# Second feed-forward of a macaron block: routed blocks as three products of rounded parts, their weights' parts made during the first

## The chip, the cores and the metric

One core of a Trainium2 chip runs the whole program in one launch. The metric is the device time of that launch in microseconds (us); lower is better. TensorE does the matrix products, ScalarE (ACT) and VectorE (DVE) the elementwise work and the moves out of PSUM, GpSimd (POOL) the indirect DMAs, SyncE (SP) issues most other DMAs.

## The reference

The model is one macaron block on 8 x 512 tokens of width 256: half a feed-forward, attention, and half a feed-forward again. Both feed-forwards use the same weights. Each is a mixture of experts: one shared expert of hidden width 1024 that all tokens pass, and 16 routed experts of hidden width 256, of which each token takes two.

```
def _swiglu(x, w1, w2, w3):
    return silu(x @ w1) * (x @ w2) @ w3

def ffn(x):                                   # x: 4096 tokens of 256
    shared = _swiglu(x, shared_w1, shared_w2, shared_w3)
    scores = sigmoid(x @ router_w)
    top = top_k(scores + expert_bias, 2)      # two experts of a token
    gates = scores of those two, 0 elsewhere
    routed = sum over e of _swiglu(x, w1[e], w2[e], w3[e]) * gates[:, e]
    return shared + routed

x = x + 0.5 * ffn(layernorm(x))
x = x + attention(layernorm(x))               # 16 heads, causal
x = x + 0.5 * ffn(layernorm(x))
```

## The kernel before, in words

The program has four stages in order: a first norm, the first feed-forward (tag `f1_`, called with `fill=True`), attention, and the second feed-forward (tag `f2_`, `fill=False`). Both feed-forwards are the same function, `feed_forward`.

Inside it, 8 chunks of 512 tokens pass the shared expert. The matrix products of the shared expert are made of rounded parts: a float32 operand is split into a high part (rounded to the type `fp32r`, by a cast on ACT) and a low part (the rest, by a subtraction on DVE), and a product is the sum of high x high, high x low and low x high, three fast matmuls for one slow float32 matmul. `up` (L943) has the shared weights as the stationary operand and 512 columns moving; `down` (L959 and L963) has the hidden values stationary and 256 columns moving.

Five chunks (`BEHIND = NC - 3`) go ahead of the routed experts and three behind them. During the five, DVE works out the routing in small linked steps (`routing`), POOL scatters the tokens' rows to an array in DRAM that is sorted by expert (`rows_by_slot`), and SP loads all 16 experts' weights into SBUF (`load_expert`, three DMAs for each).

The routed part is a pipeline over 80 blocks of 128 rows (`NB` = 80), each block of one expert. `bexp_i` is a table in SBUF of the expert of each block. In step i, TensorE does, in this order:

- it reads the table entry of block i into a register (`expert`, L998) and multiplies the block's turned rows (`xsT`) with w1 and w2 of that expert, two float32 matmuls with 512 moving columns (L1007);
- it turns the hidden values of block i-1 (two transposes, L1015) and the rows of block i+1 (two transposes, L994);
- it reads the table entry of block i-2 and multiplies the turned hidden values of that block with w3, two float32 matmuls with 256 moving columns (L1028).

The address of the weights depends on the register, so each of these matmuls has an address worked out by TensorE's own queue (FUSED_REGOPS in the rows; "PEldq" marks what that queue does itself). ACT does silu (L647) and copies the turned rows out of PSUM (L654), DVE copies the turned hidden values (L894), multiplies (L897) and copies the output rows (L904), POOL scatters them to `outputs_by_choice` (L612), and SP fetches the rows of a block ahead (`fetch`, L491), into one of four buffers that comes free when the block four before has been turned. The pipeline is written by `steps`: 4 blocks written out, a loop on each engine of 6 turns of 12 blocks, and the rest written out.

`chunks_behind` then runs the last three chunks while the routed rows are combined.

## Time and profile before

| what | us |
|---|---|
| median of 3 runs (1680.19 to 1682.17) | 1680.98 |
| the profiled execution | 1678.15 |
| its span, first to last instruction | 1676.4 |
| TensorE busy in that span | 1545.0 |
| mean granted TensorE clock, share of full | 0.967 |

The profiled execution is 2.83 us under the median and lies 1.75 us over its own span. The profile tells for each engine what was busy when, what it waited for, and for TensorE the clock that was granted. The routed part of the first feed-forward lies at 262 to 509 us of the span, that of the second at 1323 to 1569 us.

### The profile page before, as it was taken

What the parts mean: (1) busy time and instruction counts of PE and PEld (TensorE: products, weight loads), DVE (VectorE), ACT (ScalarE), POOL (GpSimd) and SP (SyncE); (2) the same over time, 40 slices, a digit from 0 to 9 for tenths busy, and PEclk for the clock granted to TensorE, in tenths of its full rate; (3) what the DMA queues carried; (4) which work ended last, traced back from release to release, by engine and by line L of the source; (5) the groups of instructions that cost most, each with busy time, mean ns of one, the idle gap of its engine ahead of it and who ended that gap; (6) DMA issues with size and microseconds to landing.
All of it is one profiled execution on the core that took longest, in us unless ns stands there. A gap on an engine that the chain in (4) does not pass through costs nothing. (4 is left out here: it accounts for less than half of the span.)

```text
span 1676.4 us, 27697 instructions
## 1 busy us (share of the span) xinstructions
PE 1545.0 (92%) x8388; PEld 1134.7 (68%) x8389; DVE 889.7 (53%) x1848; ACT 582.3 (35%) x1110; POOL 586.9 (35%) x828
## 2 busy tenths in 40 slices
PE   6699999999999957999999998948999999999998
PEld 5588875666668855666666665537888666666787
DVE  5277633333335746676677665416765333333466
ACT  1332222222222323665665554514222222222232
POOL 3328821333330014464455343402585033333100
PEclk9999999999999987999999999968999999999999
DMA  7587842222227433445545344133396222222661
GB/s 239 199 280 268 311 135 63 88 88 85 87 76 254 151 102 98 94 117 134 132 114 143 100 119 109 53 114 135 128 335 214 76 89 87 85 86 86 206 202 51
DMA packets 176953, 231.89 MB, mean 138 GB/s; under 512 B 20163, under 2 KB 136387, under 8 KB 176851
## 3 DMA queue, kind: packets, MB, share of 16 engines
q1 hardware_dynamic: 157746, 173.94, 34.7%
q0 software_dynamic: 19104, 56.64, 9.5%
q8 instruction: 57, 0.93, 0.2%
q14 instruction: 46, 0.37, 0.1%
HBM read 117.47 MB, written 83.10 MB: 120 GB/s over the span
## 5 line engine op out<-in xcount | busy, mean ns | idle before, releaser
L943 PE MATMUL f_bank<-f_xparts,f_sw 128*128 128x512 f32 x1536 | 381.6, 398 | 23.6 <-DVE f_sw L881 21.5
L943 PEld LDWEIGHTS f_bank<-f_xparts,f_sw 128*128 128x128 f32 x1536 | 285.6, 192 | 81.3 <-issue 25.8
L1007 PE MATMUL f_bank<-f_ew,f_hid 128*128 x640 | 304.3, 598 | 3.5 <-ACT f_hid L654 3.5
L612 POOL DMA_INDIRECT outputs_by_choice<-f_xq,f_home x160 | 153.8, 961 | 426.3 <-DVE f_xq L904 403.6
L1571 DVE TENSOR_REDUCE at_mx<-at_ps 128x1 f32<-128x384 f32 (+3 forms) x352 | 215.2, 633 | 136.7 <-PE at_ps L1711 136.0
L1484 ACT ACTIVATE at_pT<-at_ps 128x512 f32<-128x512 f32 (+1 forms) x352 | 194.4, 559 | 87.5 <-PE at_ps L1727 78.3
L1401 POOL TENSOR_SCALAR_AFFINE_SELECT at_pT<-at_pT 128x128 f32<-128x128 f32 (+2 forms) x352 | 124.8, 362 | 243.6 <-ACT at_pT L1484 239.7
L894 DVE COPY f_hid<-f_bank 128x256 f32<-128x256 f32 x160 | 67.9, 424 | 242.8 <-PE f_bank L1015 241.3
L1727 PE MATMUL at_ps<-at_qT,at_kT 98*128 98x256 f32 (+3 forms) x512 | 174.1, 393 | 17.5 <-DMA at_qT<-at_mT 15.4
L647 ACT ACTIVATE f_sil<-f_bank 128x256 f32<-128x256 f32 x160 | 61.5, 384 | 353.7 <-PE f_bank L1007 349.2
L1007 PEld LDWEIGHTS f_bank<-f_ew,f_hid 128*128 128x128 f32 x640 | 114.7, 190 | 98.3 <-issue 89.8
L580 POOL DMA_INDIRECT rows_by_slot<-f_xq,slot x128 | 140.7, 1099 | 110.1 <-issue 69.8
L1028 PE MATMUL f_bank<-f_ew,f_hid 128*128 x640 | 164.9, 380 | 1.1 <-DVE f_hid L894 1.1
L636 ACT CAST f_hparts<-f_hid 128x512 fp32r<-128x512 f32 x128 | 79.3, 620 | 244.7 <-DVE f_hid L833 233.3
L833 DVE TENSOR_TENSOR f_hid<-f_sil,f_bank 128x512 f32<-128x512 f32 x128 | 87.8, 686 | 126.4 <-PE f_bank L943 82.1
L1707 PE MATMUL at_ps<-at_kT,at_qT 96*128 96x512 f32 (+2 forms) x384 | 147.7, 401 | 7.7 <-DMA at_qT<-at_loT 6.2
L959 PEld LDWEIGHTS f_bank<-f_sw,f_hparts 128*128 128x128 f32 x1024 | 138.5, 190 | 23.3 <-ACT f_hparts L636 7.2
L959 PE MATMUL f_bank<-f_sw,f_hparts 128*128 128x256 f32 x1024 | 144.4, 284 | 9.1 <-ACT f_hparts L636 4.4
L835 DVE TENSOR_TENSOR f_hparts<-f_hid,f_hparts 128x512 fp32r<-128x512 f32 x128 | 92.1, 719 | 87.8 <-ACT f_hparts L636 77.5
L634 ACT ACTIVATE f_sil<-f_bank 128x512 f32<-128x512 f32 x128 | 76.5, 597 | 152.5 <-PE f_bank L943 125.9
L1028 PEld LDWEIGHTS f_bank<-f_ew,f_hid 128*128 128x128 f32 x640 | 109.1, 190 | 10.4 <-issue 2.2
L1727 PEld LDWEIGHTS at_ps<-at_qT,at_kT 98*128 98x128 f32 x512 | 90.3, 202 | 23.0 <-DMA at_qT<-at_mT 16.8
(161 smaller groups left out, 1904.4 us busy)
## 6 DMA issues: line engine op xcount, KB each, us to landing
f_ew<-in_L_ffn_routed_w_dram SPq DMA_DIRECT2D x96, 256.0 KB
f_rawx<-rows_by_slot SPq DMA_DIRECT2D x160, 128.0 KB, 1.9
f_ew<-outputs_by_choice SPq DMA_DIRECT2D x16, 1024.0 KB, 7.3
rows_by_slot<-zero POOLq DMA_DIRECT2D x10, 1024.0 KB, 18.2
f_rawx<-xn_turned SPq DMA_DIRECT2D x16, 512.0 KB
f_xq<-xn_rows POOLq DMA_DIRECT2D x32, 256.0 KB
at_qT<-at_hiT SPq DMA_DIRECT2D x64, 128.0 KB, 3.0
at_kT<-at_hiT SPq DMA_DIRECT2D x128, 64.0 KB, 3.0
```

The costliest lines, as they stand in the source:

```text
L580: nc.gpsimd.indirect_dma_start(dram.xs, bass.IndirectOffsetOnAxis(ap=g.slot[:, at:at + 1], axis=0), xq[:, h % 4, t, :], None).then_inc(sca ...
L612: nc.gpsimd.indirect_dma_start(dram.yk, bass.IndirectOffsetOnAxis(ap=home[:, i:i + 1], axis=0), yr[:, i % 4, :], None).then_inc(y_st[i % 4 ...
L835: v.tensor_tensor(hparts[:, j % 2, 1], hid[:, j % 2], hparts[:, j % 2, 0], ALU.subtract).then_inc(h_lo, 1)
L943: ins = pe.matmul(ps[j % 2][:, :], sw12[:, wp, k, w, j * P:(j + 1) * P], xparts[:, u, xp, k, :], start=(i == 0), stop=(i == 3 * KD - 1))
L959: pe.matmul(psO[t], hparts[:, j % 2, 0, t * P:(t + 1) * P], sw3[:, wp, j, :], start=(j == 0 and wp == 0 and t % 2 == 0), stop=False, skip_ ...
L1007: ins = pe.matmul(rUp[r % 2][:, :], xsT[:, r % 2, k * P:(k + 1) * P], w12[:, bass.ds(e * (KD * 2 * RH) + k * 2 * RH, 2 * RH)], start=(k == ...
L1028: ins = pe.matmul(rY[r % 2][:, 0:z.D], hrT[:, r % 2, k * P:(k + 1) * P], w3[:, bass.ds(e * (KR * z.D) + k * z.D, z.D)], start=(k == 0), st ...
L1401: p.affine_select(out=own, in_=own, compare_op=ALU.is_ge, fill=0.0, base=0, pattern=[[0, heads], [1, P]], channel_multiplier=-1).then_inc( ...
L1484: s_.activation(pT[:, i % SLOTS, 0:w], ps2[i % RING2][:, 0:w], ACT.Exp).then_inc(ex_done, 1)
L1571: v.tensor_reduce(own, ps1[i % RING1][:, 0:heads * w].rearrange("p (j a x) -> p j a x", a=min(heads, 2), x=w), AX.X, ALU.max).then_inc(mx_ ...
L1707: pe.matmul(ps[:, j * w:(j + each) * w], qT[0:ROWS, G % KEEP, (h + j) // 2, qi * P:w], kT[0:ROWS, G % KEEP, h + j:h + j + each, 0:w], star ...
L1727: ins = pe.matmul(ps[:, j * w:(j + 1) * w], kT[0:LAST_ROWS, G % KEEP, h + j, ki * P:(ki + 1) * P], qT[0:LAST_ROWS, G % KEEP, (h + j) // 2, ...
```

## The change

`exact = not fill` parts the two feed-forwards, which have run the same code before.

In the first (`exact` false) the routed blocks stay float32 products. Beside them the weights' parts are made: for each expert, in the four blocks of its turn, ACT casts three pieces of 512 columns into the high half of a staging buffer, DVE subtracts them into the low half, and SP stores the 1.5 MB of both halves to DRAM (`wparts`). There are two staging buffers, and SP waits for a store before it hands its buffer back (`part_free`).

In the second (`exact` true) SP loads the high parts of all experts where it loaded the weights (one DMA of 768 KB for an expert, not three of 256 KB), and the low parts during the routed blocks into a ring of four. A routed product is three `fp32r` products: six matmuls of 512 columns and six of 256 columns for a block where there were two and two. The row blocks and the hidden values are split by a cast on ACT and a subtraction on DVE, where there was one copy each. TensorE's steps are written out for all 80 blocks, with no loop. The table entries of a block are two now, the expert (read as before; the place of its high part is worked out from it) and the place of its low part; both are read a block ahead, between the matmuls of the block before. The table of places costs seven more small operations on DVE in the routing of chunk 1 (`block_experts`). The fetch of rows moves from SP's queue to ACT's. Of the order in a step, the turning of block i+1 now comes first.

The loop of the first feed-forward has 7 turns of 8 blocks now, with 8 blocks before it and 18 steps after it written out.

The diff, cut to its core:

```diff
+    W12, W3 = KD * 2 * RH, KR * z.D
+    EW, RING = W12 + W3, 4
+    PIECE = EW // 3
+    exact = not fill
...
+        if exact:
+            whi = m.over("whi", [P, E * EW], F32R)
+        ewf = m.sb("ew", [P, E * EW])[:]
...
             def load_expert(e):
+                if exact:
+                    sp.dma_start(whi[:, e * EW:(e + 1) * EW].bitcast(F32), dram.wparts[e * P:(e + 1) * P, 0:EW]
+                                 ).then_inc(ew_in, 16)
+                    return
...
+            if exact:
+                sp.wait_ge(h_lo, BEHIND * z.JS - 1)
+                load_low(0)
+                sp.wait_ge(b_done, BEHIND * z.JS)
+                load_low(1)
+                sp.wait_ge(sh_st[1 - last % 2], 16 * (BEHIND // 2))
+                load_low(2)
+                low_in(0)
+                store(last, last % 2)
...
+                for e in range(RING, E):
+                    end = sp.value_load(ends_i[0:1, e - RING:e - RING + 1], min_val=1, max_val=NB)
+                    sp.wait_ge(dn_done, end)
+                    load_low(e)
+                    low_in(e)
+            else:
...
+                def step(q, r, has, u):
+                    if has(-4):
+                        fetch(q + 1, r)
+                    e = parted(q)
+                    if r == 3 and e is not None:
+                        if not isinstance(e, int) or e > 0:
+                            sp.wait_ge(part_st, e * 16)
+                            sp.sem_inc(part_free, 1)
+                        sp.wait_ge(lo_made, e * 3 + 3)
+                        sp.sem_inc(g.held, 1)
+                        sp.dma_start(dram.wparts[bass.ds(e * P, P), :], stage[:, u]...).then_inc(part_st, 16)
...
         ACT, second feed-forward
+            def step_exact(q, r, has, u):
+                i = q * 4 + r
+                if has(-1):
+                    high_x(i + 1, (r + 1) % 2)
+                if has(-4):
+                    nc.scalar.dma_start(xs[:, r], dram.xs[...]).then_inc(xs_ld[r], 16)
+                if has(0):
+                    act.wait_ge(rup_done, i + 3)
+                    nc.scalar.activation(silr[:, r % 2, :], rUp[r % 2][:, 0:RH], ACT.Silu).then_inc(rs_done, 1)
+                if has(1):
+                    act.wait_ge(th_done, i)
+                    nc.scalar.copy(hrP[:, (r - 1) % 2, 0], rTh[:, 0:KR * P]).then_inc(hT_hi, 1)
...
         TensorE, second feed-forward
+            at = {}
+            if exact:
+                at[0] = [expert(0)]
+                at[0] += [at[0][0] * EW, place(0)]
+
+            def step_exact(q, r, has, u):
+                i = q * 4 + r
+                if has(-1):
+                    turn_x((i + 1) // 4, (i + 1) % 4)
+                if has(0):
+                    e, hi_at, lo_at = at[i]
+                    pe.wait_ge(xT_lo, i + 1)
+                    pe.wait_ge(rh_done, i + 1)
+                    n = 0
+                    for xp, w, base in ((0, whi, hi_at), (1, whi, hi_at), (0, ring, lo_at)):
+                        if w is ring:
+                            pe.wait_ge(lo_ready, e + 1)
+                        for k in range(KD):
+                            ins = pe.matmul(rUp[r % 2][:, :], xsP[:, r % 2, xp, k * P:(k + 1) * P],
+                                            w[:, bass.ds(base + k * 2 * RH, 2 * RH)], ...)
+                            n += 1
+                            if n == 2 and has(-1):
+                                at[i + 1] = [expert(i + 1)]
+                                at[i + 1].append(at[i + 1][0] * EW)
+                            if n == 4 and has(-1):
+                                at[i + 1].append(place(i + 1))
+                    ins.then_inc(rup_done, 1)
...
+                if has(2):
+                    pe.wait_ge(hT_lo, i - 1)
+                    pe.wait_ge(y_done, i - 1)
+                    n = 0
+                    for hp, w, base in ((0, whi, at[i - 2][1]), (1, whi, at[i - 2][1]), (0, ring, at[i - 2][2])):
+                        for k in range(KR):
+                            ins = pe.matmul(rY[r % 2][:, 0:z.D], hrP[:, r % 2, hp, k * P:(k + 1) * P],
+                                            w[:, bass.ds(base + W12 + k * z.D, z.D)], ...)
...
             turn_x(0, 0)
-            steps(pe, step)
+            if exact:
+                steps(pe, step_exact, True)
```

## Rows read from the trace of the kernel before

**Rows 1.** The page, first section: busy time, share, instructions of the engines.

```profile
PE 1545.0 (92%) x8388; PEld 1134.7 (68%) x8389; DVE 889.7 (53%) x1848; ACT 582.3 (35%) x1110; POOL 586.9 (35%) x828
```

**Rows 2.** Stretches inside the second and first routed parts: length, busy by engine, clock, DMA share, GB/s.

```profile
1340.00:1560.00 220.00, 220.00 (x875) 135.77 (x874) 85.38 (x218) 55.26 (x146) 70.18 (x73) 1.00 0.27 85
275.00:500.00 225.00, 225.00 (x895) 138.63 (x893) 87.71 (x224) 56.59 (x150) 71.42 (x75) 1.00 0.27 85
```

**Rows 3.** Timeline of one block, second routed part, TensorE: start, length, line, operation, how many.

```profile
1402.69 1.88 PE L1007 MATMUL f_bank<-f_ew,f_hid 128*128 x4
...
1404.40 0.38 PE L1015 MATMUL f_bank<-ident,f_sil 128*128 128x128 f32 x2
...
1404.84 1.03 PE L1028 MATMUL f_bank<-f_ew,f_hid 128*128 x4
...
1405.71 1.88 PE L1007 MATMUL f_bank<-f_ew,f_hid 128*128 x4
```

**Rows 4.** Timeline of TensorE in the shared expert of the second feed-forward, products of parts.

```profile
1303.20 2.91 PE L943 MATMUL f_bank<-f_xparts,f_sw 128*128 128x512 f32 x12
1305.95 1.12 PE L959 MATMUL f_bank<-f_sw,f_hparts 128*128 128x256 f32 x8
...
1307.38 0.86 PE L943 MATMUL f_bank<-f_xparts,f_sw 128*128 128x512 f32 x3
```

**Rows 5.** TensorE's queue in that block, by line: ns min/median/max, first and last start.

```profile
L1007 PEldq FUSED_REGOPS  x3: 46/46/46, 1402.4 to 1405.5; - x3
...
L998 PEldq TENSOR_LOAD <-f_bexp_i x1: 308/308/308, 1403.0 to 1403.0; - x1
L998 PEldq FUSED_REGOPS  x1: 151/151/151, 1403.3 to 1403.3; - x1
...
L1026 PEldq EVENT_SEMAPHORE  x1: 51/51/51, 1403.6 to 1403.6; - x1
...
L1028 PEldq FUSED_REGOPS  x2: 46/46/46, 1403.7 to 1403.8; - x2
...
L1005 PEldq EVENT_SEMAPHORE  x1: 51/51/51, 1404.8 to 1404.8; - x1
```

**Rows 6.** Addresses worked out by DVE's queue in the first norm, by line.

```profile
L195 DVEq FUSED_REGOPS  x8: 57/57/57, 21.7 to 32.3; - x8
...
L183 DVEq FUSED_REGOPS  x16: 57/57/93, 17.0 to 34.8; - x16
```

**Rows 7.** Groups of ACT and DVE in 1340 to 1560: busy us, mean ns, idle before.

```profile
L647 ACT ACTIVATE f_sil<-f_bank 128x256 f32<-128x256 f32 x73 | 28.0, 384 | 160.5 <-PE f_bank L1007 158.3 <-issue 2.2
...
L897 DVE TENSOR_TENSOR f_sil<-f_sil,f_bank 128x256 f32<-128x256 f32 x73 | 29.9, 410 | 0.0
```

**Rows 8.** Timeline at the start of the second routed part.

```profile
1323.18 0.44 PE L994 MATMUL f_bank<-ident,f_rawx 128*128 128x128 f32 x2 [1.34 <-DVE f_xr L799]
...
1324.18 1.98 PE L1007 MATMUL f_bank<-f_ew,f_hid 128*128 x4 [0.55 <-ACT f_hid L654]
```

**Rows 9.** Timeline in chunk 1 of the second feed-forward, where the table is made.

```profile
1193.22 0.35 DVE L785 CAST f_bexp_i<-f_bexp 1x80 int32<-1x80 f32 x1
...
1195.01 1.00 PEld L959 LDWEIGHTS f_bank<-f_sw,f_hparts 128*128 128x128 f32 x8 [0.28 <-issue]
```

**Rows 10.** Split operations of 512 columns on DVE in the shared expert, 1200 to 1320.

```profile
L835 DVE TENSOR_TENSOR f_hparts<-f_hid,f_hparts 128x512 fp32r<-128x512 f32 x27 | 18.8, 696 | 18.5 <-ACT f_hparts L636 14.4 <-issue 4.1
```

**Rows 11.** DMA: a stretch of loads alone, and the page's line of the fetch (KB, us to landing).

```profile
1580.00:1590.00 10.00, 10.00 (x62) 8.95 (x61) 6.08 (x10) 3.76 (x6) 0.00 (x0) 1.00 1.09 355
...
f_rawx<-rows_by_slot SPq DMA_DIRECT2D x160, 128.0 KB, 1.9
```

**Rows 12.** Stretches after idle TensorE: in attention, and the start of each routed part.

```profile
924.00:928.00 4.00, 4.00 (x23) 1.50 (x25) 1.71 (x3) 1.69 (x4) 0.88 (x3) 0.57 0.56 131
255.00:275.00 20.00, 16.77 (x68) 10.19 (x67) 5.14 (x12) 3.93 (x10) 0.68 (x1) 0.91 0.17 52
1321.00:1325.00 4.00, 2.11 (x12) 1.33 (x11) 1.42 (x4) 0.37 (x1) 0.00 (x0) 1.00 0.21 73
```

More of the change, by code:

```diff
@@ L54, in ps, with over @@
         return self.ctx.enter_context(self.nc.psum_tensor(self.tag + name, shape, dt))
+    def over(self, name, shape, dt=F32):
+        with self.nc.sbuf_tensor(self.tag + name, shape, dt) as at:
+            return at
     def sem(self, name):
@@ L423, in feed_forward, with steps, parted @@
         PARTS, INVERT_AT = NT * TOPK // QN, 13
[L425 to L436 removed]
+        def steps(eng, body, unrolled=False):
+            Q = 2 + (E - 2 if not unrolled else 0)
+            assert E % 2 == 0 and E + 2 < NB // 4
+            for n in range(8):
+                body(n // 4, n % 4, lambda lag, n=n: 0 <= n - lag < NB, n // 4 % 2)
+            if not unrolled:
+                with eng.Fori(0, (E - 2) // 2) as turn:
+                    for part in range(2):
+                        for r in range(4):
+                            body(turn * 2 + (part + 2), r, lambda lag: True, part)
+            for n in range(Q * 4, LAST + 1):
+                body(n // 4, n % 4, lambda lag, n=n: 0 <= n - lag < NB, n // 4 % 2)
+        def parted(q):
+            return q - 1 if not isinstance(q, int) or 1 <= q <= E else None
         def chunks_before(eng, body):
@@ L511, in _ @@
                 fetch(0, r)
-            store(BEHIND - 1, (BEHIND - 1) % 2)
-            with sp.Fori(0, NB // 4 - 1) as q:
-                for r in range(4):
-                    fetch(q + 1, r)
+            last = BEHIND - 1
+            if exact:
[7 more added lines that the diff above has]
+                store(last, last % 2)
+                low_in(1)
+                low_in(2)
+                sp.wait_ge(sh_st[last % 2], 16 * (last // 2 + 1))
+                sp.wait_ge(h_lo, BEHIND * z.JS)
+                load_low(3)
+                low_in(3)
+                for e in range(RING, E):
[4 more added lines that the diff above has]
+            else:
+                store(last, last % 2)
+                sp.sem_inc(part_free, 1)
[6 more added lines that the diff above has]
+                            sp.wait_ge(part_st, e * 16)
+                            sp.sem_inc(part_free, 1)
+                        sp.wait_ge(lo_made, e * 3 + 3)
+                        sp.sem_inc(g.held, 1)
+                        sp.dma_start(dram.wparts[bass.ds(e * P, P), :], stage[:, u].bitcast(F32).rearrange("p h n -> p (h n)")
+                                     ).then_inc(part_st, 16)
+                steps(sp, step)
+                sp.wait_ge(part_st, 16 * E)
+                sp.sem_inc(part_free, 1)
             sp.wait_ge(tx_done, NB + 4)
@@ L641, in _, with step @@
             act.sem_inc(xT_ev, 1)
-            def step(q, r, has):
+            def step(q, r, has, u):
                 i = q * 4 + r
@@ L654, in evacuate @@
                 nc.scalar.copy(xsT[:, s, :], rTx[:, 0:KD * P]).then_inc(xT_ev, 1)
-            evacuate(0, 0)
-            steps(act, step)
+            if exact:
+                high_x(0, 0)
+                steps(act, step_exact)
+            else:
+                evacuate(0, 0)
+                steps(act, step)
+                act.wait_ge(part_free, E + 1)
             chunks_behind(act, chunk)
@@ L885, in _, with step @@
             dve.sem_inc(rh_done, 2)
-            dve.sem_inc(hT_ev, 1)
+            if not exact:
+                dve.sem_inc(hT_ev, 1)
             dve.sem_inc(y_done, 2)
             dve.sem_inc(y_free, 4)
-            def step(q, r, has):
+            def step(q, r, has, u):
                 i = q * 4 + r
-                if has(1):
+                if has(1) and not exact:
                     dve.wait_ge(th_done, i)
                     v.tensor_copy(hrT[:, (r - 1) % 2, :], rTh[:, 0:KR * P]).then_inc(hT_ev, 1)
+                if has(-1) and exact:
+                    low_rows(i + 1, (r + 1) % 2)
                 if has(0):
@@ L991, in turn_x @@
                 pe.wait_ge(xs_ld[r], q * 16 + 16)
-                pe.wait_ge(xT_ev, i + 1)
+                if not exact:
+                    pe.wait_ge(xT_ev, i + 1)
+                elif i > 0:
+                    pe.wait_ge(xT_lo, i)
                 for k in range(KD):
@@ L1001, in step @@
+            def step(q, r, has, u):
                 i = q * 4 + r
@@ L1033, in _ @@
             turn_x(0, 0)
-            steps(pe, step)
+            if exact:
+                steps(pe, step_exact, True)
+                pe.wait_ge(xT_lo, NB)
+                pe.wait_ge(hT_lo, NB)
+            else:
+                steps(pe, step)
+                pe.wait_ge(xT_ev, NB + 1)
+                pe.wait_ge(hT_ev, NB + 1)
             pe.wait_ge(rh_done, NB + 2)
-            pe.wait_ge(xT_ev, NB + 1)
-            pe.wait_ge(hT_ev, NB + 1)
             pe.wait_ge(y_done, NB + 2)
```

142 lines of the change are left out of this document (108 added, 34 removed).

## The prediction

> **What bounds the kernel now.** I read first the page's busy times, for the engine that carries the span: TensorE, 1545.0 of 1676.4 us, with no other engine near it [rows 1]. That is a mean over four stages, so next the stretches inside the two routed parts, the only stages that the change touches at length: there TensorE is busy for 220.0 of 220 us and 225.0 of 225 us at full clock (2.4 GHz), DVE for 39%, ACT for 25%, and the DMA moves 85 GB/s [rows 2]. So a routed block lasts as long as its work on TensorE. The timeline of one block gives that work by parts: up from 1402.69 to 1404.40 is 1.71 us, four transposes to 1404.84 are 0.44, down to 1405.71 is 0.87, in all 3.02 us a block [rows 3]; 80 blocks are 242 us in each feed-forward. Third I read what TensorE's own queue does beside the array, since the change adds most there: in each block it works out four addresses and makes two table reads.
>
> **The array's work after.** The products of parts have the shapes of the shared expert's, so their price is in the same trace: twelve matmuls of 512 columns take 1303.20 to 1305.95, 0.229 us each, and twelve of 256 columns 1305.95 to 1307.38, 0.119 us each [rows 4]. A new block has six of each and the same four transposes: 1.37 + 0.71 + 0.44 = 2.53 us, against 3.02. If the array stayed the bound, 80 x 0.49 = 39 us would be gained.
>
> **TensorE's queue after.** This is the term that I take to decide. In the block shown, the queue works out the first up address at 1402.4, and at 1404.8 it has reached the wait ahead of the next block's up (L1005); the next first address comes at 1405.5, after a wait [rows 5]. So its pass takes 2.4 us, and about 2.45 with the last wait's own step, of 3.02: hidden today, with some 0.55 us to spare. Its parts: a table read starts at 1403.0 and the next item of the queue (the wait at L1026) at 1403.6, 0.65 us with the 308 ns of the load, the 151 ns after it and what lies between; a wait or an address takes about 0.1 us (1403.6, 1403.7, 1403.8), and the four loads and matmuls that belong to an address pass within that time [rows 5].
>
> The new block keeps two table reads (expert and place, 1.3 us) and the waits, drops two items of loop arithmetic since the steps are written out (-0.2), and adds a register for the wait on the low parts (+0.1), eight more loads and matmuls (+0.05) and addresses. There are twelve address-dependent matmuls, but only eight different addresses: x high and x low use the same two places of `whi`. Whether an address worked out once is used twice is shown in the first norm: its loop has 16 dynamic slices at L183 and 16 at L195, half of the latter equal to earlier ones, and L195 has only eight address operations [rows 6]. So I count eight, four more than now: +0.4. The pass becomes 2.45 - 0.2 + 0.1 + 0.05 + 0.4 = **2.80 us**, longer than the array's 2.53. Reading the table a block ahead takes away the wait for the value at its use, but not the 0.65 us that the queue spends on each read; the matmuls behind it in the order can't be issued meanwhile. The bounds of this term: 2.53 from below (the array) and 3.2 from above (twelve addresses, +0.4). I take 2.80, since rows 5 and 6 price each of its items. Gain: 80 x (3.02 - 2.80) = **-17.6 us**.
>
> The Trainium skill speaks for the lower end: "Advanced Engine Details and Errata", section "Sequencer and Instruction Queues", says that other engine instructions can be read and queued while a control instruction executes. By that the two matmuls behind a table read, whose addresses are known by then, would pass it, and the block would come near the array's time; no row here shows a matmul that is independent of a table read ahead of it and passes it.
>
> **What else hangs on a block.** ACT has silu and two casts of 256 columns, 3 x 0.38 = 1.15 us, and the issue of the fetch; DVE four operations, 4 x 0.41 = 1.64 us [rows 7]; both are under 2.5. The splits lengthen two chains. Rows of block i+1: turned at the start of step i, cast and subtracted 0.9 us later, needed a whole block later. Hidden values: turned after up, split after silu and the product of the block, needed after the next up, nearly 2.8 us later. So both cost nothing while a block lasts over about 2 us; if that cover fails, each 0.1 us late is 8 us in all. The fetch, moved to ACT's queue, is issued about two and a half blocks before its use (7 us) and lands in 1.9 us [rows 11], so the low parts' 768 KB beside it (2.2 us at the 355 GB/s of rows 11) are covered; on ACT only the silu stands behind it, which waits for up anyway. SP's new waits hold back only low loads, three experts ahead.
>
> **Once in the second feed-forward.** (a) Start: today 1.0 us lies between the first transposes and the first up [rows 8]; two table reads now come ahead (+1.3) and a subtraction into the chain (+0.5): +1.8. (b) DVE: seven more linked operations on one row. The last one there takes 0.35 us with its link 0.39, and the product, cast and weight load behind it come 0.28 us late already [rows 9], so there is no cover: seven at 0.2 to 0.39, I take 0.27, +1.9. (c) The tail of the pipeline has the split in its last chain twice: +0.8, of which I count 0.5. (d) Clock: in attention idle time was followed by a stretch at 0.57, and of the two routed parts that begin alike one began with a fall (0.91 over its 20 us), the other without (1.00) [rows 12]. The fall cost 0.09 x 20 = 1.8 us; with a longer idle start I count one such as half likely: +0.9. The bounds for (a) to (d) together are 3 and 8 us; sum +5.1.
>
> **The first feed-forward.** Its blocks stay at 3.02 us. The pieces are beside: ACT's cast after its copy, with over 1.5 us until the next silu; DVE's subtraction, 0.70 us [rows 10], between the output copy and the turned values, where it idles longer. SP waits for the last subtraction of an expert before it stores, and the fetch for the next group of four is queued behind that wait and the store: it comes 2 to 3 us later, then 1.5 MB pass ahead of it (4.5 us at 355 GB/s) and it lands 1.9 us after: about 9 us of the 12 that four blocks last. Covered by 2 to 3 us; POOL's scatters share the DMA engines but have four buffers. I count +0.5; bounds 0 and, if each of 16 stores makes the fetch 1 us late, +16.
>
> **Sum.** -17.6 + 5.1 + 0.5 = -12.0 us on the profiled execution's 1678.15: 1666.2. The median lies 2.8 above that execution, which gives 1669.0; between the two, **1668**.
>
> **Rivals.**
> (A) My forecast, the queue bounds the block at 2.7 to 2.9 us: 1660 to 1677. Chance 0.48.
> (B) The array bounds the block: matmuls pass the table reads, or the reads are cheaper in written-out code. -39 + 5.6 = -33.6: 1645 to 1647; with a little queue time left up to 1656. For it speaks that the array is the bound today; against it the sum of rows 5. The rule named above would give this. Chance 0.22.
> (C) The other side: the queue's pass is over 3.08 us, and the second feed-forward gets slower. That is the same mechanism with twelve addresses instead of eight or with a dearer wait on a register: 3.2 us a block is 80 x 0.18 = +14.4, with the once-only costs +20: 1698 to 1701. The point from which it decides is 3.02 - 5.6 / 80 = 2.95 us a block. Against it rows 6; for it, that the queue has only 0.55 us to spare and the change adds seven or more items. Chance 0.17.
> (D) The first feed-forward pays: a fetch behind each 1.5 MB store comes late, +8 to +16 on (A): 1676 to 1685. Chance 0.10.
> The clock is a last one: the Trainium skill, "TensorE: Matmul & The Clock Gate", section "A second HAM failure mode: psum-queue depth-cycling", tells of matmul groups with small gaps whose clock swings between the levels. A block with gaps that ran at 1.2 GHz would have 2 x 2.53 = 5.1 us of array work, and at half of the blocks the total would be some 1760. In this trace the falls stand behind idle starts [rows 12], and the routed parts ran at full clock throughout [rows 2]. Chance 0.03.
>
> **How the numbers follow.** Predicted: (A), 1668. Range 1645 to 1692: it holds (A), (D) and most of (B), and reaches towards (C), of which it leaves out the most. Faster or slower than no change by over 0.2%, about what a measurement of this kernel can tell, means under 1677.6 or over 1684.3: faster 0.45 of (A), 0.22 of (B) and 0.01 of (D), 0.68; slower (C), the clock and 0.03 of (D), 0.23; the same 0.09.
>
> **What would show it.** In the second routed part: the start-to-start time of two ups (2.80 by A, 2.53 by B, 3.2 by C); TensorE's idle time put down to issue, after the second up matmul or the fourth, once a block (A), none (B); the count of address operations at the up and down lines, four of each a block (A, B) or six (C). In the first, the routed stretch should keep TensorE busy throughout, with no wait on `rows_by_slot`. I would be wrong from the ground if TensorE in the second part waited for ACT, DVE or a low part instead of its own queue.

## The result and the profile after

The changed kernel takes 1715.05 us (median; 1705.53 to 1718.03) against 1681.58 us for the kernel before in the same session: ratio of the mean times 1.0185, 95% interval 1.014 to 1.023. It is slower by 1.85%, where 1668 us were predicted, and above the range of 1645 to 1692. A second set of its runs gave 1714.09 us and 1.017 (1.0127 to 1.0213). The first profile is of an execution of 1718.03 us, the second of one of 1704.9 us.

The page's busy times of the changed kernel, for [rows 1]: TensorE's busy time is what it was (1545.0 before), while the span grew from 1676.4 to 1716.3 us. The time went into waiting.

```profile
span 1716.3 us, 28622 instructions
...
PE 1546.4 (90%) x8708; PEld 1157.2 (67%) x8709; DVE 947.5 (55%) x1983; ACT 628.7 (37%) x1238; POOL 588.2 (34%) x828
```

Where it is, by stages, each measured from the start or end of the up matmuls of the shared chunks around it (us):

| stage | before | after | after, second profile |
|---|---|---|---|
| first feed-forward, routed blocks | 253.6 | 273.4 | 273.3 |
| attention (not touched) | 527.6 | 535.3 | 526.3 |
| second, shared chunks ahead of the blocks | 183.5 | 188.3 | 185.5 |
| second, routed blocks | 251.8 | 261.6 | 259.9 |
| start to the first shared chunk | 69.7 | 67.6 | 67.8 |
| all | 1676.4 | 1716.3 | 1703.2 |

The other stages agree within 0.3 us. The second profile separates what belongs to the change from what doesn't. The two routed stages are longer in both, by 19.8 and 8 to 10 us. The extra 7.7 us of attention did not come back. Of the 4.8 us in the shared chunks, 2.0 did.

Stretches inside the second and the first routed stage of the changed kernel, for [rows 2] (us; busy by engine and instructions; granted clock, DMA share, GB/s). The clock is at full speed (2.4 GHz) in both; in the first stage TensorE, busy without a gap before, now stands still for 17.5 of 217 us.

```profile
1400.00:1500.00 100.00, 95.30 (x513) 67.07 (x512) 48.39 (x128) 32.65 (x96) 30.61 (x33) 1.00 0.32 101
283.00:500.00 217.00, 199.54 (x777) 119.65 (x776) 103.81 (x241) 72.50 (x175) 61.85 (x65) 1.00 0.55 194
```

**A block of the second stage**, for [rows 3]: first the timeline of TensorE's matmuls in the changed kernel, from one up (L1180) to the next.

```profile
1431.93 1.36 PE L1180 MATMUL f_bank<-f_whi,f_hparts 128*128 x4
1433.42 0.73 PE L1180 MATMUL f_bank<-f_ring,f_hparts 128*128 x2
1433.99 0.38 PE L1195 MATMUL f_bank<-ident,f_sil 128*128 128x128 f32 x2
1434.12 0.72 PE L1204 MATMUL f_bank<-f_whi,f_hparts 128*128 x4
1434.68 0.40 PE L1204 MATMUL f_bank<-f_ring,f_hparts 128*128 x2
1434.92 0.38 PE L1153 MATMUL f_bank<-ident,f_rawx 128*128 128x128 f32 x2
1435.06 0.48 PE L1180 MATMUL f_bank<-f_whi,f_hparts 128*128 x1
```

From 1431.93 to 1435.06 are 3.13 us, against 3.02 before and 2.53 of array work. The matmuls seem to fill it, but their ends are modelled. The weight loads of the same stretch show where the array waits (a weight load brings in the stationary operand, here the turned rows): twice, ahead of the third up matmul and ahead of the fifth, with nothing outstanding but issue.

```profile
1431.91 0.30 PEld L1180 LDWEIGHTS f_bank<-f_whi,f_hparts 128*128 128x128 f32 x2
1432.56 0.30 PEld L1180 LDWEIGHTS f_bank<-f_whi,f_hparts 128*128 128x128 f32 x2 [0.35 <-issue]
1433.41 0.39 PEld L1180 LDWEIGHTS f_bank<-f_ring,f_hparts 128*128 128x128 f32 x2 [0.56 <-issue]
```

TensorE's own queue in that block, for [rows 5] (by line: count, ns min/median/max, first and last start):

```profile
L1157 PEldq TENSOR_LOAD <-f_both x1: 500/500/500, 1431.7 to 1431.7; - x1
L1157 PEldq FUSED_REGOPS  x1: 151/151/151, 1432.3 to 1432.3; - x1
L1157 PEldq SEQ_ASSERT  x1: 18/18/18, 1432.5 to 1432.5; - x1
...
L1160 PEldq TENSOR_LOAD <-f_both x1: 295/295/295, 1432.6 to 1432.6; - x1
...
L1160 PEldq SEQ_ASSERT  x1: 18/18/18, 1433.2 to 1433.2; - x1
...
L1180 PEldq FUSED_REGOPS  x4: 46/46/51, 1431.5 to 1433.5; - x4
...
L1204 PEldq FUSED_REGOPS  x4: 46/46/46, 1433.9 to 1434.2; - x4
```

Four address operations at the up line and four at the down line: eight, as predicted. The third up matmul's weights start at 1432.56, right behind the first read's assertion, and the second read starts at 1432.6; the fifth matmul's start behind the second read. So a matmul does not pass a table read, and the pass of the queue holds each read in full; in all 79 blocks that read ahead, the third matmul's weights start behind the first read's assertion, by 0.05 us at the least. The first read took 500 ns. Over the whole second stage, and in the first:

```profile
L1157 PEldq TENSOR_LOAD <-f_both x80: 299/442/855, 1353.2 to 1600.6; - x80
...
L1160 PEldq TENSOR_LOAD <-f_both x80: 293/302/487, 1353.9 to 1601.3; - x80
...
L1157 PEldq TENSOR_LOAD <-f_both x160: 295/303/1597, 259.1 to 524.7; - x160
```

Before, the reads of both stages took some 0.30 us, as the one of [rows 5] did (ns min/median/max):

```profile
L998 PEldq TENSOR_LOAD <-f_bexp_i x320: 294/302/905, 261.3 to 1567.2; - x160
```

Sorting the second stage's blocks by their first read gives a median of 2.92 us a block where it took under 0.33 us (22 blocks) and 3.16 us where it took 0.45 to 0.55 us (29 blocks). The second profile has 2.93 and 3.16.

**A stop in the first stage**, timeline of the changed kernel. SyncE issues the 1.5 MB store of an expert's parts at 285.44; the up of 287.18 comes on time; the next one, due at 290.2, comes at 291.44, after a wait for issue alone.

```profile
285.44 0.34 SPq L600 DMA_DIRECT2D weights_in_parts<-f_stage  x1
...
287.18 1.90 PE L1217 MATMUL f_bank<-f_ew,f_hid 128*128 x4
...
291.44 0.30 PEld L1217 LDWEIGHTS f_bank<-f_ew,f_hid 128*128 128x128 f32 x2 [1.46 <-issue]
291.44 1.98 PE L1217 MATMUL f_bank<-f_ew,f_hid 128*128 x4 [1.06 <-issue]
```

Between the two, table reads on TensorE's queue took 0.96 us (from 287.62) and 1.37 us (from 289.43). Sixteen blocks, every fourth, take 3.9 to 4.5 us; all others take 3.02 to 3.12 us, as before. What TensorE waited for in the whole stage (us, times, longest):

```profile
PE f_bank L1217 <- issue: 17.5, 16, 1.2
PE f_bank L1217 <- ACT f_hid L772: 1.8, 3, 0.6
```

Sixteen stores, sixteen stops, and no wait on `rows_by_slot`. In the trace each store has two long reads, which start some 2.0 and 3.8 us after its issue and take 1.8 us more than two reads of 0.30 us; less a slack of some 0.5 us, that is about 1.3 us a stop.

**The table on VectorE**, for [rows 9]: the linked operations from L912 on end where L968 starts, 1219.05 to 1220.75 = 1.70 us, and the weight load behind them waits 1.98 us where it waited 0.28.

```profile
1219.05 0.19 DVE L912 TENSOR_SCALAR f_bexp<-f_bexp 1x80 f32<-1x80 f32 x1
...
1220.75 0.69 DVE L968 TENSOR_TENSOR f_hid<-f_sil,f_bank 128x512 f32<-128x512 f32 x1
...
1222.14 1.01 PEld L1117 LDWEIGHTS f_bank<-f_sw,f_hparts 128*128 128x128 f32 x8 [1.98 <-ACT f_hparts L725]
```

**Two long blocks** near the end of the second stage (4.42 and 5.84 us) wait for a low part. In one, the up starts at 1567.55 and its fifth matmul at 1571.76; the fifth of the other starts at 1565.92, 0.14 us after SyncE's signal for a low part.

```profile
1567.55 1.18 PE L1180 MATMUL f_bank<-f_whi,f_hparts 128*128 x4
1571.76 0.73 PE L1180 MATMUL f_bank<-f_ring,f_hparts 128*128 x2 [3.03 <-SPq L538]
```

The routing is uneven: SyncE issues the loads that wait for the ends of experts 0, 1 and 2 at 1441.4, 1451.0 and 1535.1, so experts 0 and 2 fill most of the first 58 blocks, and then come experts of one or two blocks. SyncE waits for each low part (4.2 to 4.9 us from issue to its signal) before it issues the next, while a small expert lasts 3 to 6 us.

### The profile page after: what moved, and what is told of

It is laid out like the page before. It is cut to its first block and busy times, and to the rows that moved or that the text cites. A ratio compares the mean times of both kernels' runs of the same rounds, so it can differ in the third digit from the quotient of the medians.

```text
span 1716.3 us, 28622 instructions
## 1 busy us (share of the span) xinstructions
PE 1546.4 (90%) x8708; PEld 1157.2 (67%) x8709; DVE 947.5 (55%) x1983; ACT 628.7 (37%) x1238; POOL 588.2 (34%) x828
## 5 line engine op out<-in xcount | busy, mean ns | idle before, releaser
L701 POOL DMA_INDIRECT outputs_by_choice<-f_yr,f_home x160 | 153.8, 961 | 460.7 <-DVE f_yr L1046 395.1
L1943 PE MATMUL at_ps<-at_qT,at_kT 98*128 98x256 f32 (+3 forms) x512 | 175.3, 395 | 19.8 <-DMA at_qT<-at_mT 17.6
L1217 PE MATMUL f_bank<-f_ew,f_hid 128*128 x320 | 152.9, 600 | 19.3 <-issue 17.5
L968 DVE TENSOR_TENSOR f_hid<-f_sil,f_bank 128x512 f32<-128x512 f32 x128 | 87.9, 687 | 129.2 <-PE f_bank L1101 86.7
L1035 DVE TENSOR_TENSOR f_sil<-f_sil,f_bank 128x256 f32<-128x256 f32 x160 | 66.6, 416 | 128.9 <-issue 89.3
L1180 PE MATMUL f_bank<-f_whi,f_hparts 128*128 x320 | 105.8, 436 | 0.4 <-issue 0.2
L1217 PEld LDWEIGHTS f_bank<-f_ew,f_hid 128*128 128x128 f32 x320 | 56.4, 189 | 71.2 <-issue 68.0
L1030 DVE COPY f_hid<-f_bank 128x256 f32<-128x256 f32 x80 | 34.0, 425 | 114.0 <-PE f_bank L1225 112.1
L736 ACT ACTIVATE f_sil<-f_bank 128x256 f32<-128x256 f32 x80 | 30.7, 384 | 173.1 <-PE f_bank L1217 165.6
```

The source lines that it names most:

```text
L701: nc.gpsimd.indirect_dma_start(dram.yk, bass.IndirectOffsetOnAxis(ap=home[:, i:i + 1], axis=0), yr[:, i % 4, :], None).then_inc(y_st[i % 4 ...
L1180: ins = pe.matmul(rUp[r % 2][:, :], xsP[:, r % 2, xp, k * P:(k + 1) * P], w[:, bass.ds(base + k * 2 * RH, 2 * RH)], start=(n == 0), stop=( ...
L1217: ins = pe.matmul(rUp[r % 2][:, :], xsT[:, r % 2, k * P:(k + 1) * P], ewf[:, bass.ds(e * EW + k * 2 * RH, 2 * RH)], start=(k == 0), stop=( ...
L1943: ins = pe.matmul(ps[:, j * w:(j + 1) * w], kT[0:LAST_ROWS, G % KEEP, h + j, ki * P:(ki + 1) * P], qT[0:LAST_ROWS, G % KEEP, (h + j) // 2, ...
```

## The experiments

Two questions: why the first stage pays at each store, and what bounds a block of the second.

### First stage: the store, the pieces, or neither

Theory: the store's reading of SBUF lengthens the table reads on TensorE's queue. Rivals: the 512-column pieces on ScalarE and VectorE; a late fetch behind the store, as the prediction's rival (D) has it.

**e1_f1_parts** puts the second feed-forward back to float32.

```diff
-    exact = not fill
+    exact, make = False, fill
```

The pieces, the store and the waits for them stand under `make`.

> First half of the change alone: the first feed-forward makes and stores the weights' parts as in the changed kernel, the second computes its routed blocks in float32 as the kernel before does and reads no parts. Stages are taken from the traces: routed blocks of the first feed-forward 253.6 us before, 273.4 us changed; routed blocks of the second 251.7 and 261.6 us. If the making and storing of the parts costs what the changed kernel's first stage shows, that stage takes 272 to 275 us here, the second routed stage 251 to 253 us, and the time is 1681 + 20 = 1701 us (1697 to 1705). If the first stage is long for another reason (its code lies elsewhere in the program, the second feed-forward's allocation), it takes under 260 us and the time is under 1690 us.

Measured: first stage 273.5 us, second 251.7 us, 1699.56 us (1697.56 to 1702.05), ratio 1.0117 (1.009 to 1.0144). The first half of the change costs its 20 us alone, and the stage is not long because of what follows.

**e2_f1_no_store** is e1 without the transfer.

```diff
-                        sp.dma_start(dram.wparts[bass.ds(e * P, P), :], stage[:, u].bitcast(F32).rearrange("p h n -> p (h n)")
-                                     ).then_inc(part_st, 16)
+                        sp.sem_inc(part_st, 16)
```

> As e1_f1_parts, but SyncE never stores the parts to DRAM (it raises the semaphore of the store instead); the second feed-forward reads no parts, so the output is that of e1. ScalarE and VectorE still make every piece. Theory: the store's reading of SBUF lengthens TensorE's table reads; then the first routed stage falls from 273 to 254 us (253 to 256) and no table read there takes over 0.95 us. The late-fetch rival (SyncE's fetch queued behind the 1.5 MB store) gives the same 254 us. The rival that the 512-column pieces on ScalarE and VectorE delay the blocks gives 272 to 275 us.

Measured: first stage 251.7 us, 1676.9 us in all. The pieces cost nothing. Against this stage the sixteen stores cost 21.7 us, not 19.8: in the 253.6 us of before the granted clock was 0.91 in the first 20 us [rows 12], in e2 and in the changed kernel 1.00. The table reads of the stage (same columns as above):

```profile
L1159 PEldq TENSOR_LOAD <-f_both x160: 294/301/932, 260.2 to 504.2; - x160
```

The long read left is like that in the kernel before, whose longest is 905 ns; both start 1.3 us after the issue of a store of 512 KB (`x_plus_shared`) at the start of the stage.

**e3_f1_store_only** is e1 with pieces for expert 0 alone and all sixteen stores.

```diff
-                        sp.wait_ge(lo_made, e * 3 + 3)
+                        if isinstance(e, int) and e == 0:
+                            sp.wait_ge(lo_made, 3)
+                        sp.wait_ge(y_done, q * 4 + 4)
...
-                        sp.dma_start(dram.wparts[bass.ds(e * P, P), :], stage[:, u].bitcast(F32).rearrange("p h n -> p (h n)")
+                        sp.dma_start(dram.wparts[bass.ds(e * P, P), :], stage[:, 1].bitcast(F32).rearrange("p h n -> p (h n)")
...
-                if make and r < EW // PIECE and e is not None:
+                if make and r < EW // PIECE and isinstance(e, int) and e == 0:
```

> The other half: pieces are made for expert 0 alone, and SyncE stores that same 1.5 MB tile sixteen times, at the blocks where the changed kernel stores. The parts in DRAM are those of expert 0 alone and nothing reads them: the second feed-forward computes in float32. Theory (the store does it): first routed stage 270 to 275 us, table reads up to 1.6 us in every fourth block. Rival (the pieces do it): 253 to 256 us. If both were needed, between: 258 to 268 us.

Measured: 267.2 us, 1692.7 us in all. That is 13.6 of the 19.8 us, under what the theory said and inside what was written for "both needed". The waits:

```profile
PE f_bank L1222 <- issue: 10.6, 16, 1.1
```

Still sixteen stops, shorter by 0.4 us each. So the store alone stops TensorE. That the pieces lengthen each stop is not shown, since e3 moves the store too: SyncE waits for `y_done` in place of `lo_made`. Most stores of e3 have a first long read within 0.9 us of their issue (2.0 us in e1) and mostly lengthen three or four reads, by 1.64 us in all, where e1 has two reads and 1.83 us; spread over more blocks, more of it falls into the slack. Which of the two makes the 6 us was not separated.

**e5_f1_split** cuts each store into three, issued as their pieces are made.

```diff
-                    if r == 3 and e is not None:
+                    if 1 <= r <= EW // PIECE and e is not None:
...
+                        own = slice((r - 1) * PIECE, r * PIECE)
+                        rows = dram.wparts[bass.ds(e * P, P), :].rearrange("p (h n) -> p h n", h=2)
+                        sp.dma_start(rows[:, :, own], stage[:, u, :, own].bitcast(F32)).then_inc(part_st, 16)
```

> The changed kernel, with the first feed-forward's store of an expert's parts (1.5 MB, once in four blocks) cut into three of 512 KB, each issued in the block that made its piece. The same bytes go by the same queue. Theory: a store lengthens the table reads on TensorE's queue while it drains SBUF; the queue pass of a first-stage block (about 2.45 us by the prediction) has 0.57 us of slack under the array's 3.02, so a third of the lengthening in each of three blocks is mostly absorbed: first routed stage 256 to 266 us instead of 273.4. If the lengthening only moves and is not absorbed (the cost goes with the bytes): 270 to 275 us. If a large store's late fetch were the cause, also about 256 us. Second routed stage as in the changed kernel, 261 us.

Measured: 263.4 us, 1705.24 us in all. The longest read falls from 1.60 to 1.19 us, and half of the cost is gone. This fits the theory and doesn't tell it from (D).

**e6_f1_no_check** leaves all transfers as in the changed kernel and drops the two assertions behind each table read of the first stage.

```diff
-                return pe.value_load(bexp_i[0:1, 0, bass.ds(i, 1)], min_val=0, max_val=E - 1)
+                return (pe.value_load(bexp_i[0:1, 0, bass.ds(i, 1)], min_val=0, max_val=E - 1) if exact else
+                        nc.values_load(bexp_i[0:1, 0, bass.ds(i, 1)], engines=(mybir.EngineType.PE,), min_val=0,
+                                       max_val=E - 1, skip_runtime_bounds_check_because='made on chip'))
```

> The changed kernel, with TensorE's two table reads a block of the first feed-forward without the two bounds assertions behind each (0.29 us a read in the trace). Stores, pieces and transfers are as in the changed kernel. Theory: the queue pass falls from about 2.45 to 1.87 us, the slack under 3.02 rises from 0.57 to 1.15 us, and of the 1.2 us lost in every fourth block most goes: first routed stage 254 to 264 us. Rival (the fetch of the next rows comes late behind the 1.5 MB store): 272 to 275 us, since nothing of the transfers changes.

Measured: 261.6 us, 1707.65 us in all. What TensorE waited for:

```profile
PE f_bank L1219 <- issue: 4.8, 15, 0.6
```

The transfers are the same, the longest read still takes 1.51 us, and yet 12 of the 20 us are gone (in e5 and e6 the clock was 0.91 in the first 20 us of the stage, so each gained some 1.7 us more than its stage shows). It is TensorE's queue that runs late, then, not a fetch; (D) named the right stage and the wrong mechanism.

### Second stage: queue or array

Theory: the sum of TensorE's queue bounds the block. Rivals: the array, or the chain over ScalarE and VectorE.

**e4_f2_one_read** works out the place in the ring from the expert's register.

```diff
-                                at[i + 1].append(place(i + 1))
+                                at[i + 1].append(((at[i + 1][0] * 3) & 3) * EW)
```

> The changed kernel with one table read a block in the second feed-forward in place of two: the place in the ring comes from the expert's register in three register operations. Array work, ScalarE, VectorE and transfers are as they were. Theory (TensorE's queue bounds the block at 3.13 us): the pass loses a read of about 0.6 us and gains about 0.1 us, so a block takes 2.6 us (2.53, where the array would bound it, to 2.75), the second routed stage goes from 261.6 to about 221 us (215 to 232) and the time from 1715 to about 1675 us (1668 to 1686). Rival (the array itself, whose modelled ends fill 95% of the stage, or the chain over ScalarE and VectorE bounds the block): 3.1 us a block, 1712 to 1718 us.

Measured: second stage 227.8 us, 1679.91 us (1670.85 to 1685.62), ratio to before 0.9991 (0.9963 to 1.0018). The timeline of TensorE, from one up to the next:

```profile
1461.01 1.18 PE L1180 MATMUL f_bank<-f_whi,f_hparts 128*128 x4
...
1463.55 1.18 PE L1180 MATMUL f_bank<-f_whi,f_hparts 128*128 x4
```

2.54 us in nearly every block, the array's time of the prediction's rival (B) to 0.01 us. One table read a block had held the whole stage above that. With shorter blocks the low parts come later still: four blocks of 4.81, 6.73, 3.79 and 6.69 us, behind this wait.

```profile
PE f_bank L1180 <- SPq L538: 7.8, 4, 2.7
```

**e9_f2_place_unchecked** keeps the second read and drops its assertions, with the edit of e6 in `place`.

> The changed kernel, with the second of its two table reads a block (the place in the ring) kept but without the two bounds assertions behind it; all else as in the changed kernel. Theory (the block of the second stage is the sum of TensorE's queue, down to the array's 2.54 us seen in e4): the pass loses 0.29 us, so a block takes 2.84 us (2.78 to 2.90) instead of 3.13 and the second routed stage 261.6 - 23 = 238 us (234 to 243). Rival (only a read itself, not its checks, holds the queue, or the checks overlap the matmuls): 3.05 to 3.15 us a block, 256 to 263 us.

Measured: second stage 237.8 us, as expected, and 1690.89 us in all, but the median block takes 2.68 us, not 2.84; three long blocks (6.23, 6.14 and 4.90 us) make up the rest. The two reads of its second stage, place and then expert:

```profile
L1157 PEldq TENSOR_LOAD <-f_both x80: 294/308/700, 1350.6 to 1574.2; - x80
...
L1161 PEldq TENSOR_LOAD <-f_both x80: 296/303/460, 1349.9 to 1573.5; - x80
```

The expert's read is back at 303 ns from 442. Taking 0.29 us out of the pass moved the reads to another moment relative to the transfers, and that gave some 0.15 us more: in the trace the scatter's packets run from 1.5 to 2.05 us after its instruction starts, and most of the expert's reads start 0.75 to 1.25 us after it, where most of those in the changed kernel start 1.25 to 1.5 us after it and last into the packets. The expectation had taken the lengthening as fixed.

**e12_small_scatter** asks which transfer lengthens the reads.

```diff
-                nc.gpsimd.indirect_dma_start(
-                    dram.yk, bass.IndirectOffsetOnAxis(ap=home[:, i:i + 1], axis=0), yr[:, i % 4, :], None
-                ).then_inc(y_st[i % 4], 16)
+                if exact:
+                    pool.dma_start(dram.yk[i * P:i * P + 1, :], yr[0:1, i % 4, :]).then_inc(y_st[i % 4], 16)
+                    continue
```

> The changed kernel, with each of GpSimd's 80 scatters of 128 KB in the second feed-forward replaced by a plain transfer of 1 KB (one row) on the same queue; the outputs of its experts don't reach DRAM, so the final sum is not the reference's. In two profiles of the changed kernel a block whose first table read took under 0.33 us lasted 2.94 us, one with a read of 0.45 to 0.55 us 3.16 us, and the long reads lie beside the scatter's reading of SBUF. Theory (the scatter lengthens the reads): nearly all first reads at 0.30 us, 2.94 us a block (2.90 to 2.98) and the second routed stage at 246 to 252 us, against 261.6 and 259.9. Rival (ScalarE's row fetches or the low parts' loads lengthen them): reads of 0.5 us remain in a third of the blocks, stage 257 to 262 us.

Measured: no first read over 314 ns, and 2.94 us a block outside the long ones; second stage 254.0 us and 1710.44 us in all, over the expected 252 because three blocks waited longer for low parts (5.06, 7.43 and 3.93 us).

```profile
L1160 PEldq TENSOR_LOAD <-f_both x80: 296/303/314, 1353.2 to 1593.2; - x80
```

So GpSimd's scatter, 128 KB out of SBUF, lengthens the reads of the second stage; the row fetches and the low parts, which go into SBUF and are unaltered here, do not. The run does not part the scatter's reading of SBUF from its being an indirect transfer. And 2.94 less the assertions' 0.29 is 2.65, near e9's 2.68: the pass is a sum. (Its first stage, unaltered, took 276.2 us, 3 us above the others: the granted clock was 0.83 in its first 20 us, 1.00 in the changed kernel. So stages that begin behind idle time are known to 2 or 3 us.)

### Attention, and once more

**e10_before_unrolled** writes the second stage's steps of the kernel before out on TensorE.

```diff
-            steps(pe, step)
+            if fill:
+                steps(pe, step)
+            else:
+                for n in range(LAST + 1):
+                    step(n // 4, n % 4, lambda lag, n=n: 0 <= n - lag < NB)
```

> The kernel before with one edit: TensorE's routed blocks of the second feed-forward are written out one by one, as the change does, in place of a loop; float32 arithmetic and two reads a block as before. It asks why attention, which the change doesn't touch, took 530 to 535 us in the six profiles with the written-out second stage and 526 to 528 us in the four without. If the longer program does it: attention 530 to 536 us here and about 1687 us in all. If that is chance, or goes with another part of the new second stage: 526 to 528 us and 1679 to 1684 us. The second routed stage stays at 251 to 252 us in either case, since the array bounds its block at 3.02 us.

**e11_after_again** is the changed kernel, unaltered.

> The changed kernel once more, unaltered, for a second profile: what repeats belongs to the change. Expected: first routed stage 273 to 274 us, second 261 to 263 us, both within 1 us of the first profile. The table of row values on VectorE (1.7 us in the second feed-forward's shared chunks) repeats. Open: attention (535 us in the first profile) and the one-off 3.6 us at the end of the fourth shared chunk; if they go with the program they return within 2 us, if they are chance they move.

Measured: attention 535.6 us in e10, as if the longer program did it, but 526.3 us in e11, whose program is the one that took 535.3 us in its first profile. So it goes with neither the change nor the length of the program. Most of it is TensorE's own time: the same matmuls kept it busy for 458.4 us in the first profile and 451.4 us in the second, at a mean granted clock of 0.91 and 0.92.

```profile
624.80:1160.10 535.30, 458.38 (x3099) 310.43 (x3097) 310.48 (x643) 269.76 (x497) 226.71 (x454) 0.91 0.41 112
625.50:1151.40 525.90, 451.39 (x3066) 306.80 (x3095) 310.32 (x643) 269.67 (x497) 226.16 (x454) 0.92 0.42 114
```

The timed executions of the kernel before go the same way, from 1674.7 us at a mean clock of 0.970 to 1699.43 us at 0.956. What sets the clock of an execution stays open. e10 took 1687.33 us (ratio 0.9991; 0.996 to 1.0021), its second stage 251.3 us: writing the loop out costs nothing. In e11 the routed stages came back within 0.1 and 1.7 us (within 1 us was expected), and what the shared chunks took above the table's 1.7 us, mostly at the end of the fourth, shrank from 3.1 to 0.3 us.

### A version that beats both

**e7_split_one_ahead** joins e4 and e5 and issues the next low part before it waits for the last.

```diff
                     load_low(e)
-                    low_in(e)
+                    if e > RING:
+                        low_in(e - 1)
+                low_in(E - 1)
```

> Three edits of the changed kernel together: the split store of e5_f1_split; the one table read of e4_f2_one_read; and SyncE waits for the low part of expert e-1 only after it has issued the load of expert e, where the changed kernel waits for each load (4.5 us) before the next is issued. In e4 four blocks near the end of the second stage took 4.8, 6.7, 3.8 and 6.7 us instead of 2.54 us, one after another behind such loads. Theory: these fall to under 3 us each, second routed stage 227.8 - 11 = 217 us (214 to 221); with the first stage at 256 to 266 us the time is 1648 to 1664 us. Rival (the bandwidth of the loads, not their order, sets these waits): second stage 226 to 229 us, time 1660 to 1675 us.

Measured: 1659.66 us (1656.83 to 1661.03), ratio 0.9839 (0.9804 to 0.9874). First stage 262.4 us, second 218.5; no block of the latter takes over 3.6 us, so it was mostly the order of the loads and not their bandwidth.

**e8_all** adds e6's unchecked reads in the first stage.

> e7_split_one_ahead with the unchecked reads of e6_f1_no_check in the first feed-forward as well. Theory: with 1.15 us of slack a block and a third of each store in it, the first routed stage goes back to 253 to 256 us; second routed stage 217 us as in e7; time 1640 to 1656 us, faster than both kernels. Rival (the lengthening of the reads is larger than the slack in any split): first stage over 260 us and no gain over e7.

Measured: 1657.75 us (1652.33 to 1663.94), ratio 0.9845 (0.9816 to 0.9874); first stage 252.1 us, second 217.8. The second stage is as expected, the first 1 us under its range, the median 2 us above its own; the profiled execution has 1649.5 us of span. The timed executions do not tell e8 from e7 (means of 1658.4 and 1659.3 us); that the first stage gained another 10 us rests on one profile of each. Stretches in the second and first stage (columns as above), and what TensorE still waited for in the first:

```profile
1400.00:1500.00 100.00, 99.78 (x628) 87.10 (x627) 59.38 (x158) 40.03 (x118) 36.56 (x38) 1.00 0.48 155
283.00:500.00 217.00, 216.83 (x859) 133.10 (x858) 111.29 (x261) 77.38 (x188) 69.01 (x72) 1.00 0.61 200
```

```profile
PE f_bank L1225 <- ACT f_hid L775: 1.7, 3, 0.6
PE f_bank L1156 <- DVE f_xr L937: 1.3, 1, 1.3
PE f_bank L1225 <- issue: 0.2, 1, 0.2
```

Both stages are bound by the array again, with all stores, scatters and fetches in place. A caution from the program's order, not run: SyncE waits for the down product of an expert's last block, which TensorE has behind the up products of the next two blocks. So with two neighbouring experts of at most one block together, the later wait of e7 could stand still for good; the order of the changed kernel would need three such neighbours.

## Why the prediction was wrong

**What held.** The array's work: 2.53 us a block predicted from [rows 4], 2.54 in e4. Eight addresses, as counted from [rows 6]. The direction of the bound: the queue, not the array, with the idle time put down to issue ahead of the third and fifth up matmuls. VectorE's table: 1.70 us, +1.9 predicted. The start of the second stage: from the last shared up to the first routed up 5.9 us before, 8.0 after, +2.1 for +1.8. The clock: 0.91 in the first 20 us of the stage in both profiles of the changed kernel, where the kernel before had 1.00, so the half-counted fall came. The last rival, a clock that swings in blocks with gaps, did not: it was 1.00 over 1400 to 1500. The tail went the other way, 6.9 to 6.3 us, for +0.5. ScalarE, VectorE and the fetch on ScalarE's queue cost nothing a block.

**The step that failed in the second stage** is the pass of 2.80 us. With reads of 0.30 us it is 2.94 (e12), and with the scatter's effect on the first read 3.08 in the first profile and 3.05 in the second, means outside the long blocks. The missing 0.14 us: addresses start 0.124 us apart in the trace of the changed kernel (L1204), where I took 0.1, so that four more cost 0.5 and not 0.4; and the last wait of the pass before was counted with its own 0.05 us, where the next item starts 0.106 us after a wait (L1026 and L1028 before), so that pass was 2.51 and not 2.45. The other 0.1 to 0.14 us: I priced the reads by [rows 5], where one read took 308 ns with slack behind it, and never asked what lengthens a read. The term of -17.6 became +4.3 us (79 steps of 3.024 before, of 3.079 after). That is rival (C)'s outcome, by its own break-even of 2.95, but not by its mechanism of twelve addresses; and 3.08 lies inside the bounds that the prediction gave this term, 2.53 and 3.2.

**The rule behind rival (B)**, from the Trainium skill ("Advanced Engine Details and Errata", section "Sequencer and Instruction Queues": other engine instructions can be read and queued while a control instruction executes) would have given 2.53 us, as the prediction read it. The trace differs: with the addresses known, the third up matmul's weights start at 1432.56, after the assertion of the read ahead of it, and only in e4, with one read gone, does the block reach the array's time.

**The step that failed in the first stage** is "+0.5; bounds 0 and +16". It looked for the store's cost in the fetch and in the DMA's bandwidth. The fetch was never late. The store lengthens table reads from 0.30 to as much as 1.6 us on a queue with some 0.5 us a block to spare, a slack that the prediction had itself worked out and used for the other stage only. It cost 19.8 us against the stage before and 21.7 us against e2, outside the bound either way.

**Not foreseen:** the waits for low parts. "Three experts ahead" was a count of experts, not of blocks; with uneven routing three experts can be four blocks, and 768 KB took 4.2 to 4.9 us, not the 2.2 of full bandwidth. Two long blocks, 4 us. In them TensorE waited for a low part, which the prediction had named as a sign of being wrong from the ground.

**The sum redone.** 1668 + 22 (the pass) + 4 (low parts) + 19 (the stores) = 1713, against 1715.05. That it closes to 2 us is partly luck: the executions lie between 1705.53 and 1718.03 us.

## What to carry to other kernels

Before adding register reads or dynamic addresses to a loop, add up the engine's own queue per turn and compare it with the array's time; leave slack, and treat each read as a thing that a large transfer out of SBUF beside it can lengthen. A large store beside a loop with reads is best cut into pieces and the reads kept few and unchecked: here that took back all 20 us of one stage, and one read less a block 34 us of the other. And profile a kernel twice before explaining a few us in a stage that the change doesn't touch.

## What was unexpected in the hardware

A register load on TensorE's queue takes 0.30 us, mostly 0.4 to 0.56 us beside a scatter of 128 KB out of SBUF, and up to 1.6 us (1.76 in e1) beside a store of 1.5 MB; a 512 KB store gave up to 1.28 us (e8). That the transfers do it is shown (e2, e12); by which path is not. The cost of the two assertions behind a read is some 0.29 us, paid when the queue is the bound. And one and the same kernel took 526 us for attention in one execution and 535 us in another, with TensorE busy for 451 and 458 us of it.
